# Moving the split between dense blocks and gathered groups in a graph network, with the edge window product in bf16 parts

## The diff under test

- The five later passes take 55 dense blocks instead of 57 (the two blocks that came first, nodes of blocks 55 and 56, are left out), and 87 gathered groups instead of 83. The first two of these groups hold edges that the dense blocks have counted already; their one-hots are made from a masked list. Gathering starts in slot 1 instead of slot 5, and a slot has 4.42 pieces instead of 4.8. The first pass keeps 57 blocks and 83 groups.
- In the edge network `qtable`, its windows and the turned one-hots are bf16: the table holds three bf16 parts per row, and the window product is three bf16 products. The last phase (`l2c`) makes these parts, with the steps that the other phases have, a step later than before.
- In phase `l2c` the unit's product comes one piece later in its slot.
- The edge lists and row numbers are made in the first pass, one step every third quad, instead of in the start.

```diff
+DENSE = (57, 55, 55, 55, 55, 55)
+FROM = [0 if n == DB else HEAD for n in DENSE]
+FIRST_OF = [2 * n - 1 for n in DENSE]
+GATHERED = [GROUPS - g for g in FIRST_OF]
+BEGIN = [g - 108 for g in FIRST_OF]
+MASKS = 2
+PIECES_FIRST, PIECES_HUNDREDTHS = 10, {57: 480, 55: 442}
+def pieces_before(a, t):
+    if t <= BEGIN[a]:
         return 0
-    return min(DB * AC, PIECES_FIRST + (t - 1 - SKIP) * PIECES_TENTHS // 10)
+    return min(DENSE[a] * AC, PIECES_FIRST + (t - 1 - BEGIN[a]) * PIECES_HUNDREDTHS[DENSE[a]] // 100)
...
+LISTS_AT = {1 + 3 * n: n for n in range(12)}
...
-PRODUCT_AFTER = {"l0b": 1, "l1": 1, "l2a": 1, "l2b": 1, "l2c": 0}
+PRODUCT_AFTER = {"l0b": 1, "l1": 1, "l2a": 1, "l2b": 1, "l2c": 1}
...
-        qtable = dram("qtable", (NPAD + WIN, D))
+        qtable = nc.dram_tensor("qtable", (NPAD + WIN, PQ), BF16, kind="Internal").ap()
...
-        QW = sb("QW", [P, 5, D])
+        QW = sb("QW", [P, PLACE, PQ], BF16)
...
-        OHT = [work[:, 3584 + k * GE:3584 + (k + 1) * GE] for k in range(2)]
+        OHT = [work[:, 3584 + k * GE:3584 + k * GE + GE // 2].bitcast(BF16) for k in range(2)]
...
# GpSimd, rows_of
-                    tile = (DG + g) * TPG + i
+                    tile = (FIRST_OF[a] + g) * TPG + i
...
# ScalarE, unit step of l2c, and the same three for both last units
                     store_rows(s, phase, half, u)
+                    first_part(s, phase, half, u)
+                    second_part(s, phase, half, u)
+                    store_parts(s, phase, half, u)
...
# VectorE, l2c
+                    if q == 3 and not after:
+                        halves(half, u)
+                    if q == 3 and after:
+                        rest(s, phase, half, u)
+                        third_part(s, phase, half, u)
...
# VectorE, edge_masks
+                for n, split in enumerate(SPLITS):
...
+                    link(dve.tensor_scalar(BELOW[:, :, :], BELOW[:, :, :], float(split * WIN), FAR, ALU.is_lt, ALU.mult))
+                    link(dve.tensor_tensor(MASKED_REL[:, n, :].rearrange("p (g i) -> p g i", i=TPG), rel, BELOW[:, :, :],
+                                           ALU.add))
...
# VectorE, beside(a)
+                def make_own(g, bank, when):
+                    if DENSE[a] == DB or g >= MASKS:
+                        make(g, bank, when, f_sum, f_oh, first=FIRST_OF[a], tiles_of=OHB)
+                        return
+                    dve.wait_ge(f_sum, when)
+                    one_hot(OHB[bank], MASKED_REL[:, SPLITS.index(DENSE[a]), g * TPG:(g + 1) * TPG], PLACES
+                            ).then_inc(f_oh, 1)
...
# VectorE, first_pass
+                def lists_step(n):
+                    if n < 7:
+                        row_numbers(n)
+                    elif n < 10:
+                        (edge_lists, edge_places, edge_masks)[n - 7]()
+                    else:
+                        make_group(n - 10)
...
# TensorE, first_layer
-                    pe.matmul(PS[0:D, bank, 0:n * P], QW[:, q, :], OHT[k][:, b * HE:b * HE + n * P], start=True, stop=False)
+                    for m in range(3):
+                        pe.matmul(PS[0:D, bank, 0:n * P], QW[:, q, m * D:(m + 1) * D], OHT[k][:, b * HE:b * HE + n * P],
+                                  start=(m == 0), stop=False)
...
# TensorE, with_dense(a): the slots of 55 blocks
-                for t in range(TURNS * SLOTS):
+                for t in slots_of(a):
                     slot(t)
```

More of the change, by code:

```diff
@@ L93, with slots_of @@
 SETUP_TURNED = SETUP_ROWI + 1
-SETUP_DONE = SETUP_TURNED + 6 + 3 + 3 + 2 + 4 + 4 + 2 + 6
+SETUP_DONE = SETUP_TURNED + 6 + 3 + 3 + 2 + 4 + 4 + 2 + 7 + 1 * 8
 COUNTED = SETUP_DONE + 4
 DEGREES = COUNTED + 5 + 3
-PIECES_FIRST, PIECES_TENTHS = 10, 48
-def pieces_before(t):
-    if t <= SKIP:
-        return 0
-    return min(DB * AC, PIECES_FIRST + (t - 1 - SKIP) * PIECES_TENTHS // 10)
+DENSE = (57, 55, 55, 55, 55, 55)
[3 more added lines that the diff above has]
+BEGIN = [g - 108 for g in FIRST_OF]
+DENSE_0 = [sum(DENSE[:a]) for a in range(7)]
+GATHERED_0 = [sum(GATHERED[:a]) for a in range(7)]
+SPLITS = sorted(set(DENSE) - {DB})
+MASKS = 2
+PIECES_FIRST, PIECES_HUNDREDTHS = 10, {57: 480, 55: 442}
+def pieces_before(a, t):
+    if t <= BEGIN[a]:
+        return 0
+    return min(DENSE[a] * AC, PIECES_FIRST + (t - 1 - BEGIN[a]) * PIECES_HUNDREDTHS[DENSE[a]] // 100)
+def slots_of(a):
+    return range(min(0, BEGIN[a]), TURNS * SLOTS)
 PLACE = 4
@@ L125, with unit_slots @@
 UT = 5
-def unit_slots():
+def unit_slots(a):
     slots, free = {}, 0
     for u in range(TURNS - 1):
-        done = (HEAD + SIDE * (u + 1)) * AC + TURN_AT + 1
-        first = max(free, next(t for t in range(TURNS * SLOTS) if pieces_before(t + 1) >= done))
+        done = (HEAD - FROM[a] + SIDE * (u + 1)) * AC + TURN_AT + 1
+        first = max(free, next(t for t in range(TURNS * SLOTS) if pieces_before(a, t + 1) >= done))
         second = max(first + 4, (u + 1) * SLOTS + UNIT_AT)
@@ L137, in unit_slots, with units_in @@
     return slots
[L140 to L146, removed]
+UNIT_SLOTS = [unit_slots(a) for a in range(6)]
+def units_in(a, t):
+    return [(half, u, t - UNIT_SLOTS[a][half, u]) for u in range(TURNS - 1) for half in range(HALVES)
+            if 0 <= t - UNIT_SLOTS[a][half, u] < 4]
 PHASES = ("in", "l0a", "l0b", "l1", "l2a", "l2b", "l2c")
-PRODUCT_AFTER = {"l0b": 1, "l1": 1, "l2a": 1, "l2b": 1, "l2c": 0}
+PRODUCT_AFTER = {"l0b": 1, "l1": 1, "l2a": 1, "l2b": 1, "l2c": 1}
 PER = {"uns": (0, 1, 1, 0, 0, 0, 0), "ags": (0, 1, 1, 1, 1, 1, 1), "hts": (0, 1, 1, 0, 0, 0, 0), "out": (0, 1, 1, 1, 1, 1, 1),
@@ L247, in build @@
         WTR = work[:, 2560:2560 + 4 * P].rearrange("p (c k) -> p c k", c=4)
-        IN_TILE = work[:, 2560:2560 + (GROUPS + 1) * TPG]
+        IN_TILE = GF[:, 0:(GROUPS + 1) * TPG]
         IOI = work[:, 3200:3200 + MW + 1].bitcast(I32)
@@ L301, in build @@
         SQ_2, H_2, XL_2 = (MULT[:, k * 3 * D:(k + 1) * 3 * D] for k in range(3))
-        BASE_I, LAST_I = rowi[:, 0:GROUPS], rowi[:, GROUPS:2 * GROUPS]
+        BASE_I, LAST_I = rowi[:, :], work[0:1, 7456:7456 + GROUPS].bitcast(I32)
         C_ROW, CX_ROW, BASE_F, NE_ROW = (rowf[:, k * GROUPS:(k + 1) * GROUPS] for k in range(4))
@@ L437, in block_nodes, with place_of, landed @@
             return (d + SPLIT if d < HEAD else d - HEAD) * WIN
[L439 to L446, removed]
+        def place_of(a, g):
+            return (g + BEGIN[a]) % PLACE
+        def landed(a, g):
+            place = place_of(a, g)
+            earlier = sum(place_of(b, n) == place for b in range(a) for n in range(GATHERED[b]))
+            return (earlier + g // PLACE + 1) * 16 * TPG
         def rows_dram(ap, t0, n):
@@ L480, in buffers @@
             if apart(phase, half, u):
-                return XC_2, SQ_2, H_2, HTS_2, NPT_2, XL_2, QB_2, AGS_2, st[4:8]
-            return XC, SQ, H, HTS, NPT, XL, QB, AGS[phase > 1], st[0:4]
+                return XC_2, SQ_2, H_2, HTS_2, NPT_2, XL_2, SQ_2, AGS_2, st[4:8]
+            return XC, SQ, H, HTS, NPT, XL, SQ, AGS[phase > 1], st[0:4]
         def banks(phase, half, u):
@@ L602, in new_parts @@
                             if m == first + n - 1:
-                                load_pieces(0, a * DB, first, n)
+                                load_pieces(FROM[a], DENSE_0[a] - FROM[a], first, n)
                     if a < 3:
@@ L828, in first_aggregation @@
             def first_aggregation():
+                window_rows(1)
                 pool.wait_ge(s_parts, 16 * UNITS)
[L831 to L832 removed]
+                pool.wait_ge(s_src, 7)
+                c = 2
                 for g in range(GG):
@@ L856, in aggregation @@
                     pool.nop(nofuse=True)
-                    for g in range(GG):
-                        for i in range(tiles_of(g, GG)):
+                    for g in range(GATHERED[a]):
+                        for i in range(tiles_of(g, GATHERED[a])):
                             rows_of(a, g, i)
@@ L967, in store_rows @@
                 t0, n, v = tiles(half, u)
-                h, xl, qb = (buffers(phase, half, u)[k] for k in (2, 5, 6))
+                h, xl = (buffers(phase, half, u)[k] for k in (2, 5))
                 if PHASES[phase] == "l2c":
@@ L998, in store_parts @@
                 act.wait_ge(s["lo"], this(s, "lo", phase, v))
+                if PHASES[phase] == "l2c":
+                    rows = buffers(phase, half, u)[4][:, 0:n * PQ].rearrange("p (j q) -> p j q", q=PQ)
+                    act.dma_start(rows_dram(qtable, t0, n), rows).then_inc(s["q"], 16)
+                    return
                 stored = n_beside if beside_last(half, u) else s["par"]
@@ L1104, in last_units @@
                         store_rows(s, phase, half, u)
+                    for half in range(HALVES):
+                        first_part(s, phase, half, u)
+                    for half in range(HALVES):
+                        second_part(s, phase, half, u)
+                    for half in range(HALVES):
```

(75 more changed lines are left out.)

109 lines of the change are left out of this document (57 added, 52 removed).

## The computation

```python
h = relu(layernorm(x)); x = x + L0(h)   # depth 2: agg = segment_sum((h @ W0 + b0)[src], dst); [h @ W1 + b1, agg] @ W2 + b2; / std
h = relu(layernorm(x)); x = x + L1(h)   # segment_sum(h[src] @ W + b, dst) / degree
h = relu(layernorm(x)); x = x + L2(h)   # three graph convolutions: 3 segment sums
h = relu(layernorm(x))
e = relu(concat(h[src], h[dst]) @ Wm1 + bm1) @ Wm2 + bm2
m = segment_sum(e * drop_mask, dst)
x = x + relu(concat(h, m) @ Wu1 + bu1) @ Wu2 + bu2
```

## The kernel as it stood

| | us |
|---|---|
| median of 3 runs | 9426.39 (9424.43 to 9463.56) |
| profiled execution | 9424.09 (span 9422.3) |
| TensorE busy | 7631.7 (81%) |
| VectorE busy | 3565.6 (38%) |
| ScalarE busy | 1586.5 (17%) |
| GpSimd busy | 5401.5 (57%) |

### One profiled run, no edit

How to read it: one execution, slowest core, us unless ns; L and a number is a source line. 1 busy time by engine, 2 the same in 40 slices (tenths; PEclk the granted TensorE clock), 3 DMA queues, 4 the chain that set the end, 5 groups by cost and what they waited for, 6 DMA issues and landing times. The chain is left out here.

```text
span 9422.3 us, 139557 instructions
## 1 busy us (share of the span) xinstructions
PE 7631.7 (81%) x53583; PEld 5808.0 (62%) x53583; DVE 3565.6 (38%) x7450; ACT 1586.5 (17%) x3173; POOL 5401.5 (57%) x5560
## 2 busy tenths in 40 slices
PE   3888888888878888788878888788876777777777
PEld 1656665666656666566656666566665666666666
DVE  8777775233322333222222222222233333333333
ACT  4666664000100000000000000000000111111111
POOL 1455554555546666566656665555546666666665
PEclk9999998999989999899989999899987888888888
DMA  6333334444545555454554555554544444444443
GB/s 142 104 112 115 112 108 136 141 148 148 152 156 155 160 158 163 155 149 150 153 163 147 153 151 156 157 151 143 149 137 110 121 120 123 120 123 119 122 120 107
DMA packets 568304, 1298.02 MB, mean 138 GB/s; under 512 B 261397, under 2 KB 326360, under 8 KB 560472
## 3 DMA queue, kind: packets, MB, share of 16 engines
q1 hardware_dynamic: 295076, 805.83, 26.3%
q0 software_dynamic: 177744, 371.65, 16.5%
q10 hardware_dynamic: 94948, 113.19, 3.5%
HBM read 1092.62 MB, written 204.98 MB: 138 GB/s over the span
## 5 line engine op out<-in xcount | busy, mean ns | idle before, releaser
L2367 PE MATMUL PS<-PARTS,work 128*128 128x288 bf16 x27930 | 3825.1, 293 | 489.7 <-issue 407.1
L2367 PEld LDWEIGHTS PS<-PARTS,work 128*128 128x128 fp8e4 x27930 | 2769.5, 100 | 1369.7 <-issue 664.5
L821 POOL DMA_INDIRECT GF<-newparts,SRC x1640 | 1562.3, 953 | 1267.9 <-PE PS L2347 452.3
L821 POOL DMA_INDIRECT work<-newparts,SRC x1655 | 1581.3, 955 | 1011.3 <-issue 445.3
L810 POOL DMA_INDIRECT GF<-table,SRC x1563 | 1478.2, 946 | 893.7 <-issue 420.3
L805 POOL DMA_INDIRECT GF<-newparts,SRC x659 | 747.1, 1134 | 588.8 <-PE PS L2446 402.5
L2494 PE MATMUL PS<-PARTS,work 128*128 128x289 bf16 x5586 | 1027.2, 296 | 0.0
L2313 PE MATMUL PS<-work 128*96 128x128 f32 x3126 | 616.1, 379 | 480.5 <-issue 249.4
L1157 ACT ACTIVATE work<-PS 128x396 fp8e4<-128x396 f32 x1824 | 861.9, 502 | 482.8 <-PE PS L2424 332.7
L2313 PEld LDWEIGHTS PS<-work 128*96 128x96 f32 x3126 | 562.4, 243 | 513.3 <-issue 512.8
L2424 PE MATMUL PS<-FREE 128*128 128x396 bf16 x1824 | 622.7, 343 | 229.9 <-ACT work L1157 109.7
(11 more groups left out here) (283 smaller groups left out, 5849.8 us busy)
## 6 DMA issues: line engine op xcount, KB each, us to landing
work<-amat SPq DMA_DIRECT2D x285, 896.0 KB
work<-amat SPq DMA_DIRECT2D x285, 672.0 KB
work<-in_dst_dram SPq DMA_DIRECT2D x195, 512.0 KB
amat<-work SPq DMA_DIRECT2D x57, 1568.0 KB
work<-in_edge_attr_dram SPq DMA_DIRECT2D x195, 384.0 KB
GF<-newparts,SRC POOLq DMA_INDIRECT x2299
PARTS<-newparts SPq DMA_DIRECT2D x35, 1008.0 KB, 9.0
work<-newparts,SRC POOLq DMA_INDIRECT x1655
```

Of the source, the lines that this page charges most:

```text
L821: pool.indirect_dma_start(GP[place_of(g)][:, i, :], None, part_rows[a % 2], bass.IndirectOffsetOnAxis(ap=SRC[:, tile:tile + 1], axis=0)).t ...
L2367: last = pe.matmul(PS[:, dense_bank(d), 0:PQ], AB[m][:, jj * WIN:(jj + 1) * WIN].bitcast(FP8), PARTS[:, j * PQ:j * PQ + PQ], start=(j == 0 ...
```

## Expected

The prediction took TensorE to set the pace in the later passes and the edge network. Passes about -100 us, edge network about -125 and the rest about -10 sum to -235 us, giving 9190 us, range 9095 to 9285.

## On the chip

Slower: a run takes 1.2% more time than it did.

The changed kernel takes 9547.9 us (median, 9529.6 to 9572.7) and the kernel before, timed beside it, 9438.1 us: the ratio is 1.0116, with a 95% interval of 1.0100 to 1.0133. It is slower by about 110 us (1.2%), where 235 us less was forecast. The profiled executions are 9546.8 and 9422.3 us long, 124.5 us apart.

What follows compares the result with a forecast made beforehand.

Steps and rivals of the forecast that it cites:

- TensorE sets the pace in both stages: Five later passes and edge network: TensorE, busy 1022 of 1200 us in the passes, bounds the time.
- The slot (TensorE's turn of dense pieces and one gathered group) stays over the 10 us of the gathers: Five later passes: a slot of about 12.8 us shortens by about 0.7 us, still above eight gathers' 10 us.
- 134 us less of dense work, 27 us more of gathered products, -100 us net: Five later passes: 980 dense products fewer, 20 x 8 gathered products more, some 6 us of turns; about -100 us.
- 0.7 us less in each group of the edge network, -125 us: Edge network, 196 groups: window product from 2.4 to about 1.7 us, 140 us, partly meeting the gathers' 9.7 us; about -125 us.
- The start gains some us, the last phase costs a few, -10 us together: Some 15 us of list work moves from start to first pass; last phase gets four more steps per unit; about -10 us.
- The strongest way to the other side: Passes: gather issue paces, 20 more groups cost 200 us, shorter products give nothing; about 9620 us; slower given 0.03.

## Afterwards

### Why the prediction was wrong

The main cause of the slower time: the length of a gathered group is set by its burst of gathers, eight of 1.25 us and about 1.9 us after them, and not by TensorE's work. The change gave each of five passes four groups more, at 11.9 us each, 238 us in all, and the dense products that it took away gave only part of that back: the passes grew by 88 us. With one gather less in each group of the passes, and the dense work untouched, the kernel took 8775.6 us, about 599 us less than the changed kernel (an estimate, 1.0116 times the 9266.8 us of the kernel before on that chip); the passes themselves were 548 us shorter than with eight gathers on the same chip. With 2 of 14 dense products left out, and the gathers untouched, it took 9316.9 us, only about 36 us less by the same kind of estimate, where TensorE's pace would have given 520 us. With the split alone put back to 57 blocks and 83 groups, the kernel was 0.2% faster than the kernel before on its chip, and so about 1.4% faster than the changed one.

Point by point:

- **TensorE sets the pace in both stages.** Wrong, and the step on which all else stood. It was read from two things. TensorE was busy for 1022 of 1200 us, which is so, but this is not a fixed amount of work: with 980 dense products fewer the records show 32 us more on them, and the same 26950 dense products take 3629.9 us with seven gathers per group in the passes and 3807.8 us with eight. And GpSimd's idle time before its gathers was said to be mostly waits for TensorE's gathered sums: the row puts 243.6 of 654.0 us down to them, and 301.2 us to the steps between gathers. Besides, the signal was often late. In the three middle passes of the kernel before, VectorE read the gathered sums at once (within 0.1 us of the recorded end of the products) in 42% of the groups, and more than 1.5 us late in 37%; in the changed kernel it is 15% and 69%, and the median delay went from 0.6 to 2.7 us. So before the change TensorE was the last to finish in part of the groups, close above the floor; what it saved turned into delay of its signal, and the groups kept their 11.9 us. The lower granted clock (0.93 after 0.96) does not explain it: with 2 of 14 products left out it was 0.89, and a group took 11.72 us. The steadiness was there to be seen before: in the edge network nine groups in ten took between 11.77 and 11.94 us, although every eighth holds some 4 us more of TensorE's work.
- **The slot (TensorE's turn of dense pieces and one gathered group) stays over the 10 us of the gathers, so there is room.** Wrong, and with the first the step that failed. Ten microseconds counted the issues only. From the start of the last gather to the next group's first it takes another 3.2 us where 1.25 was counted, and that made the floor 11.9 us, against 12.05 us per group by the median and 12.2 us by the mean of the middle passes: room for 0.1 to 0.3 us, not for 0.7. The 12.8 us that the prediction named took in the ends of passes too.
- **134 us less of dense work, 27 us more of gathered products, -100 us net.** The products changed so in number, TensorE's busy time on the dense ones did not fall (3825.1 to 3857.2 us), and the passes grew by 87.9 us: four groups of 11.9 us in each of five passes are 238 us, and the other groups gave back about 150 us, half of it in the first and the last pass. In these two, groups ran over the floor (means of 13.0 and 13.2 us per group before, 12.6 and 12.7 after), and there shorter slots did help: the last pass has four more groups in the same time.
- **0.7 us less in each group of the edge network, -125 us.** The window product did fall, by 0.45 us (six bf16 products take 1.96 us, not the 1.7 us scaled from 288 columns). The edge network did not: 2281.5 and 2281.2 us. Each group has the same floor of 11.8 us; with seven gathers it fell to 10.3 us (from 11.7 us with eight on that chip) and the kernel by about 256 us. The forecast had seen such a floor, but put it at the 9.7 us of the gathers alone.
- **The start gains some us, the last phase costs a few, -10 us together.** Not settled in size. In the two traces the first dense block is summed 6.6 us earlier, the thirteenth 11 us later, with the list work now between them, and the first later pass starts 34 us later. But this part varies by as much with nothing changed: two kernels that differ only behind it, the ones with seven gathers in the passes and in the edge network, end the first pass 40 us apart on one chip (last dense sum at 1539.0 and 1579.1 us; in the kernels before and after it is 1591.6 and 1625.0 us). And with the split put back, everything else together was 16 us faster than the kernel before on another chip, so that the 34 us cannot be a steady price of this part.
- **The strongest way to the other side: issue of gathers paces, 20 more groups at 10 us, about 9620 us.** This is what happened in kind. Its size was too high, since the other 83 groups of a pass still had a little over the floor to give back.

What was shown and what was not: that the burst sets the floor is shown in both stages by taking one gather out (1.40 and 1.41 us less per group), and that TensorE's work hardly counts at this floor by taking products out in the passes and by the shorter window product in the edge network. That the reply of TensorE comes late while the burst runs is seen in the traces, with four replies of one group of the edge network held for 3 to 6 us and released within 0.3 us; with one wait for two groups, and so sixteen gathers in a burst, a reply was held some 10 us and the kernel was 28% slower, of which a part can be that each pair also had to wait for one group more. That the burst is what holds the replies is argued from this coincidence. What in it does so was not found: with 112 instead of 128 rows per gather a group took 11.80 us, as long as before, and no run kept the gathers and changed their path.

The Trainium skill, "DMA: Bandwidth & Descriptors", section "Anatomy of one DMA — SWDGE (gpsimd) path", gives a DMA issued by GpSimd a fixed cost of about 2 us, most of it the wait until the last byte is confirmed. The traces have a pause of about this size: 2.2 us pass from the end of the last gather's issue to the next group (3.2 less 0.95 us). They do not show that it is this cost, nor why TensorE's signals come with it.

### What to carry to other kernels

Before pricing work by the busiest engine, look at how evenly the stage's period repeats: a group that takes 11.8 us to within 0.1 us, whether or not it holds 4 us more of TensorE's work, is not paced by TensorE. Where GpSimd issues gathers in bursts, as here, try the burst and the tail after it as the floor of the stage, in this kernel 8 x 1.25 + 1.9 us; in it a gather saved was worth 1.4 us per group, and products saved next to nothing. An idle gap that an engine's signal ends says who spoke last, not who was slow: compare the recorded end of that work with the time at which the waiting engine starts.

### What the runs showed of the hardware that was not expected

- In one group of the edge network in the changed kernel, the four signals of TensorE's products that ended by its records at 8408.5, 8410.0, 8410.9 and 8411.8 us are in the trace's own list of semaphore updates at 8414.31, 8414.42, 8414.52 and 8414.61 us, 0.1 us apart. In the same time one signal from VectorE to SyncE passed without such delay (a VectorE instruction ended at 8409.62 us and SyncE went on at 8409.65 us).
- A gather of 112 rows took nearly as long to issue as one of 128 (926 to 937 ns against 944 to 955 ns), and seven gathers instead of eight saved 1.4 us per group on the same chip, a little more than the 1.25 us between two of them.
- Sixteen gathers behind one wait cost much more than two bursts of eight with a wait each: 15.2 us per group on average in the edge network against 11.7 us. In the burst whose timeline was read, a signal of TensorE got out only 4 us after the last gather, some 10 us after its products had ended; that a wait between the bursts is what lets such signals through is a guess from this.
- The granted clock in the passes' stretch (4200 to 5400 us) went from 0.96 to 0.93 with less dense work, and to 0.89 with fewer products still. With seven gathers per group, where TensorE was busy for 1068 of 1200 us instead of 1008, it was 0.97.
